# The first adjacency layer as (adj x) W0 with x stationary, and f16 pairs in both adjacency layers

**Trace summary.** One profiled execution on the slowest core, in us unless ns is written; L12 is line 12 of the kernel. 1 busy time (PEld: TensorE's weight loads), 2 busy tenths in 40 slices (PEclk: granted clock), 3 DMA queues, 4 the chain that ended last, 5 costly groups with the idle time before them and its releaser, 6 DMA issues. The chain is left out here.

```text
span 2382.5 us, 50316 instructions
## 1 busy us (share of the span) xinstructions
PE 2248.0 (94%) x18445; PEld 1739.2 (73%) x18445; DVE 1836.7 (77%) x3890; ACT 985.5 (41%) x1095; POOL 262.8 (11%) x102
## 2 busy tenths in 40 slices
PE   8999999899999999999999999799994779999997
PEld 7888888544444444444888888688884779999987
DVE  5888887466666676667666666688886899999998
ACT  4444443300000000001555555200005999999994
POOL 0000000100000000000011111100000015554633
PEclk9999999899999999999999999899996999999998
DMA  6878876100000000101666656233323012221310
GB/s 186 251 244 254 257 244 188 42 10 19 9 18 9 9 18 9 45 0 33 199 197 193 203 186 211 66 91 100 103 88 112 15 59 64 64 82 31 105 37 19
DMA packets 240703, 242.42 MB, mean 102 GB/s; under 512 B 11878, under 2 KB 238504, under 8 KB 240552
## 3 DMA queue, kind: packets, MB, share of 16 engines
q1 hardware_dynamic: 240552, 240.47, 32.8%
HBM read 206.80 MB, written 33.62 MB: 101 GB/s over the span
## 5 line engine op out<-in xcount | busy, mean ns | idle before, releaser
L842 PE MATMUL ps<-S,hi 128*128 128x512 f32 x1984 | 703.9, 398 | 9.2 <-DVE lo L606 9.2
L1012 DVE SCALAR_TENSOR_TENSOR acc<-ps,node,acc 128x256 f32<-128x256 f32 x1024 | 443.6, 479 | 205.8 <-PE ps L1076 199.7
L844 PE MATMUL ps<-S,lo 128*128 128x256 f32 x2048 | 570.7, 281 | 0.0
L1496 PE MATMUL ps<-V,m_pos 128*128 128x130 f16 x4096 | 491.0, 220 | 64.1 <-DVE m_neg L1330 52.1
L1279 ACT ACTIVATE step<-s_bc,s_less 128x1024 int8<-128x1024 f32 x473 | 495.1, 1137 | 11.2 <-DVE m_neg L1330 11.2
L1498 PE MATMUL ps<-V,m_neg 128*128 128x130 f16 x4096 | 490.5, 221 | 0.0
L1496 PEld LDWEIGHTS ps<-V,m_pos 128*128 128x128 fp8e5 x4096 | 401.4, 98 | 77.0 <-DVE m_neg L1330 75.7
L842 PEld LDWEIGHTS ps<-S,hi 128*128 128x128 f32 x1984 | 373.9, 188 | 94.2 <-issue 5.7
L1498 PEld LDWEIGHTS ps<-V,m_neg 128*128 128x128 fp8e5 x4096 | 398.0, 97 | 0.0
L844 PEld LDWEIGHTS ps<-S,lo 128*128 128x128 f32 x2048 | 388.8, 190 | 2.9
L1076 PE MATMUL ps<-w2hi,HT_hi 128*128 128x512 f16 x1024 | 388.1, 379 | 0.0
(11 more groups left out here) (164 smaller groups left out, 1791.0 us busy)
## 6 DMA issues: line engine op xcount, KB each, us to landing
raw<-in_adj_t SPq DMA_DIRECT2D x256, 512.0 KB, 4.6
mask<-m SPq DMA_DIRECT2D x128, 128.0 KB, 2.9
raw<-mask SPq DMA_DIRECT2D x128, 128.0 KB, 2.0
M<-mask SPq DMA_DIRECT2D x32, 512.0 KB, 4.3
x<-xn SPq DMA_DIRECT2D x48, 256.0 KB, 5.4
w2raw<-in_w SPq DMA_DIRECT2D x32, 256.0 KB, 2.9
xr<-x SPq DMA_DIRECT2D x32, 256.0 KB, 4.3
s_bc<-s_rows SPq DMA_DIRECT2D x16, 512.0 KB, 4.2
```

Of the source, the lines that this page charges most:

```text
L842: pe.matmul(ps[:, bank, :], hi[:, k % RING, j, part], S[:, jt, :], start=go, stop=False)
L844: last = pe.matmul(ps[:, bank, 0:D], lo[:, k % RING, j, part], S[:, jt, 0:D], start=False, stop=False)
L1012: dve.scalar_tensor_tensor(acc[:, n], ps[:, n % 8, k * D:(k + 1) * D], node[:, n, ds(2 * q + k, 1)], acc[:, n], ALU.mult, ALU.add).then_in ...
L1496: pe.matmul(ps[:, t, 0:W2], m_pos[:, slot, t // 2, j, part].bitcast(F8), V[:, h, jt, 0].rearrange("p q f -> p (q f)"), start=go, stop=stop)
```

**Starting point.**

| what | value |
| --- | --- |
| median of three runs | 2383.99 us |
| profiled execution, its own time | 2384.3 us |
| span of the profile | 2382.5 us |
| TensorE matmul busy | 2248.0 us (94%) |
| TensorE weight loads busy | 1739.2 us (73%) |
| VectorE busy | 1836.7 us (77%) |
| ScalarE busy | 985.5 us (41%) |
| GpSimd busy | 262.8 us (11%) |
| HBM read, written | 206.80 MB, 33.62 MB |

**Task.**

```python
# layer 0
support = jnp.matmul(x, W)
out = jnp.matmul(adj, support) + b
return jax.nn.relu(out)
# layer 1
node = h @ W1
hw = jnp.einsum('nc,kcf->nkf', h, W2)
x = jnp.einsum('nk,nkf->nf', node, hw)
x = adj @ x
x = x + node @ b
return jax.nn.relu(x)
```

**Modification.** The first adjacency stage absorbs the projection stage. It computes y = adj x for strips of 512 output rows, with 128 x 128 tiles of x stationary (f16 high and low, x scaled by 64) and 512 columns of adj moving (f16 high and low, adj scaled by 64), three products per tile: high-high, high-low, low-high. y comes out transposed, is split into an f16 pair and multiplied with the W0 pair during the next strip. The x rows are loaded and split during the first strip. The W1 product runs in the tail of this stage, and the first two pairs of W2 are loaded and split in it. The quadratic stage loses its setup and its H copy scaled by 1/256 and starts its sum with a plain product. The second adjacency stage keeps its tiling with f16 tiles for fp32r ones. Cut to its core:

```diff
-LOWQ = 256.0
+UP_ADJ = 64.0
+UP_X = 64.0
+UP_W = 256.0
+UP_ACC = 0.125
+SB = 512
+ST = SB // P
+CJ = 2
+C1 = KQ + D
...
+def stage_first(net, x, adj_t, mask, x_new, w0, b0, w1, w1_t, b1, w_a_t, a2):
...
+    S_hi = net.take("X_hi", [P, nt, D], F16)
+    S_lo = net.take("X_lo", [P, nt, D], F16)
+    raw = net.take("raw0", [P, RING, CJ, SB], F32)
+    hi = net.take("hi0", [P, RING, CJ, SB], F16)
+    lo = net.take("lo0", [P, RING, CJ, SB], F16)
...
+            for c in range(RING):
+                load_x(c)
+                load(c)
             sp.dma_start(w_raw[:], w0.rearrange("(c p) f -> p c f", p=P)).then_inc(w_in, 16)
-            load(1)
-            for b in range(2, nb):
-                sp.wait_ge(turned, b - 1)
-                load(b)
-            load_first_strip(net, sp, 0)
+            sp.dma_start(bias_bc[:, 0], b0.rearrange("(a f) -> a f", a=1).broadcast_to([P, D])).then_inc(bias_in, 16)
+            for s in range(NS):
+                for c in range(NC):
+                    g = s * NC + c
+                    if s == 0 and c + RING < NC:
+                        load_x(c + RING)
+                    if g + RING < NS * NC:
+                        load(g + RING)
+                    if c % 2:
+                        store_mask(g // 2)
+                    if c == 11:
+                        at_least(sp, chain, (s - 1) * E + RESID)
+                        sp.dma_start(xr[:], x_rows[s]).then_inc(xr_in, 16)
+                    if c == 15 and s:
+                        keep(s - 1)
...
+            def rows_hi(c):
+                act.wait_ge(x_in[c % RING], 16 * (c // RING + 1))
+                act.activation(S_hi[:, CJ * c:CJ * c + CJ], xs[:, c % RING], ACT.Copy, scale=UP_X).then_inc(s_hi, 1)
+            def split(g):
+                act.wait_ge(raw_ready[g % RING], 16 * (g // RING + 1))
+                at_least(act, pe_done, g + 1 - RING)
+                act.activation(hi[:, g % RING], raw[:, g % RING], ACT.Copy, scale=UP_ADJ).then_inc(hi_ready, 1)
+            def turned_sums(s):
+                act.wait_ge(pe_done, (s + 1) * NC)
+                at_least(act, projected, s * HALVES)
+                act.activation(yt_hi[:], sums(s), ACT.Copy, scale=1.0 / (UP_ADJ * UP_X)).then_inc(y_hi, 1)
...
+            def rows_lo(c):
+                dve.wait_ge(s_hi, c + 1)
+                dve.wait_ge(x_in[c % RING], 16 * (c // RING + 1))
+                part = slice(CJ * c, CJ * c + CJ)
+                dve.scalar_tensor_tensor(S_lo[:, part], xs[:, c % RING], UP_X, S_hi[:, part],
+                                         ALU.mult, ALU.subtract).then_inc(s_lo, 1)
+            def split(g):
+                dve.wait_ge(hi_ready, g + 1)
+                dve.wait_ge(raw_ready[g % RING], 16 * (g // RING + 1))
+                at_least(dve, pe_done, g + 1 - RING)
+                dve.scalar_tensor_tensor(lo[:, g % RING], raw[:, g % RING], UP_ADJ, hi[:, g % RING],
+                                         ALU.mult, ALU.subtract).then_inc(lo_ready, 1)
+            def bytes_of(g):
+                q = g // 2
+                at_least(dve, mask_out[q % 2], 16 * (q // 2))
+                at = g % 2 * CJ
+                dve.tensor_scalar(m8[:, q % 2, :, at:at + CJ], raw[:, g % RING].rearrange("p j (r i) -> p r j i", i=RB),
+                                  0.0, ONE, ALU.is_gt, ALU.mult).then_inc(mask_ready, 1)
+            def turned_sums(s):
+                dve.wait_ge(y_hi, s + 1)
+                at_least(dve, projected, s * HALVES)
+                dve.scalar_tensor_tensor(yt_lo[:], sums(s), 1.0 / (UP_ADJ * UP_X), yt_hi[:],
+                                         ALU.mult, ALU.subtract).then_inc(y_lo, 1)
+            def bias(s):
+                dve.wait_ge(projected, (s + 1) * HALVES)
+                at_least(dve, chain, s * E)
+                if s == 0:
+                    dve.wait_ge(bias_in, 16)
+                dve.scalar_tensor_tensor(y[:], ps[:, 5:7, :].rearrange("p b (t f) -> p (b t) f", f=D), 1.0 / UP_W,
+                                         bias_bc[:].broadcast_to([P, ST, D]), ALU.mult, ALU.add).then_inc(chain, 1)
...
+            def chunk(s, c):
+                g = s * NC + c
+                if s == 0:
+                    pe.wait_ge(s_lo, c + 1)
+                pe.wait_ge(lo_ready, g + 1)
+                if c == 0:
+                    at_least(pe, y_lo, s - 1)
+                for j in range(CJ):
+                    jt = c * CJ + j
+                    for d in range(DC):
+                        cols = slice(d * P, d * P + P)
+                        bank = DC * (s % 2) + d
+                        pairs = ((S_hi, hi), (S_hi, lo), (S_lo, hi))
+                        for i, (a, m) in enumerate(pairs):
+                            last = pe.matmul(ps[:, bank, :], a[:, jt, cols], m[:, g % RING, j],
+                                             start=jt == 0 and i == 0, stop=jt == nt - 1 and i == len(pairs) - 1)
+                last.then_inc(pe_done, 1)
+            def project_strip(s):
+                pe.wait_ge(y_lo, s + 1)
+                pe.wait_ge(wlo_ready, 1)
+                at_least(pe, chain, (s - 1) * E + BIAS)
+                for t in range(ST):
+                    out = ps[:, 5 + t // TB, t % TB * D:t % TB * D + D]
+                    part = slice(t * P, t * P + P)
+                    n = 0
+                    for d in range(DC):
+                        for a, w in ((yt_hi, w_hi), (yt_hi, w_lo), (yt_lo, w_hi)):
+                            last = pe.matmul(out, a[:, d, part], w[:, d], start=n == 0, stop=n == 3 * DC - 1)
+                            n += 1
+                    if t % TB == TB - 1:
+                        last.then_inc(projected, 1)
+            def turn(s):
+                pe.wait_ge(chain, s * E + E)
+                at_least(pe, ht_lo, s * HALVES)
+                if s == 0:
+                    pe.wait_ge(ident_ready, 1)
+                for half in range(HALVES):
+                    for t in range(TB):
+                        for d in range(DC):
+                            at = (t * DC + d) * P
+                            last = pe.transpose(ps[:, (4, 7)[half], at:at + P],
+                                                xn[:, half * TB + t, d * P:d * P + P], net.ident[:])
+                    last.then_inc(turned, 1)
+            def node(n):
+                pe.wait_ge(ht_lo, n // TB + 1)
+                if n < 4:
+                    at_least(pe, node_out, n - 1)
+                elif n < 6:
+                    pe.wait_ge(node_out, n - 1)
+                elif n >= 8:
+                    pe.wait_ge(node_out, n - 3)
+                cols = slice(n * P, n * P + P)
+                m = 0
+                for d in range(DC):
+                    for a, w in ((HT_hi, first_hi), (HT_hi, first_lo), (HT_lo, first_hi)):
+                        last = pe.matmul(ps[:, node_bank(n), 0:C1], a[:, d, cols], w[:, d], start=m == 0,
+                                         stop=m == 3 * DC - 1)
+                        m += 1
+                last.then_inc(nodes, 1)
+            for s in range(NS):
+                for c in range(NC):
+                    chunk(s, c)
+                    if s and c == 4:
+                        project_strip(s - 1)
+                    if s == 2 and c == 6:
+                        pe.wait_ge(wb_in, 32)
+                        pe.wait_ge(ht_lo, HALVES)
+                        for d in range(DC):
+                            last = pe.matmul(ps[:, 7, d * D:d * D + D], w1t_sb[:, d * P:d * P + P], b1_sb[:],
+                                             start=True, stop=True)
+                        last.then_inc(wb, 1)
+                    if s == 3 and c == 6:
+                        pe.wait_ge(rep, 1)
+                        pe.wait_ge(ht_lo, 2 * HALVES)
+                        pe.matmul(ps[:, 7, 0:D], a_rep[:], wat[:], start=True, stop=True).then_inc(vec, 1)
+                    if s and c == 13:
+                        if s == 2:
+                            pe.wait_ge(wb_sb, 1)
+                        if s == 3:
+                            pe.wait_ge(vec_done, 1)
+                        turn(s - 1)
+            pe.wait_ge(f_lo, 1)
+            pe.wait_ge(y_lo, LAST)
+            for n in range(4):
+                node(n)
+            project_strip(LAST)
+            for n in range(4, 13):
+                node(n)
+            turn(LAST)
+            for n in range(13, nt):
+                node(n)
...
-        hi = net.take("hi", [P, RING, JC, RB], F32R)
-        lo = net.take("lo", [P, RING, JC, RB], F32R)
+        hi = net.take("hi", [P, RING, JC, RB], F16)
+        lo = net.take("lo", [P, RING, JC, RB], F16)
...
-        net.S = net.take("S1", [P, net.NT, 2 * D], F32R)
+        net.S = net.take("S1", [P, net.NT, 2 * D], F16)
...
-                    dve.tensor_tensor(lo[:, k % RING], raw[:, k % RING], hi[:, k % RING].bitcast(F32),
```

(185 more changed lines are left out.)

395 lines of the change are left out of this document (155 added, 240 removed).

**Estimate beforehand.** TensorE was taken to bound the kernel: 407 us for 452 ahead of the quadratic loop (45 less), the loop unchanged, 28 us less in the second adjacency layer, giving 2312 us, between 2294 and 2338.

**After the run.** Change in run time: -3.4%.

The changed kernel takes 2301.86 us (2301.54 to 2302.34, four runs) for 2384.03 us: a ratio of 0.9655, 95% interval 0.9643 to 0.9668, 82 us less. 2312 us was forecast, with 2294 to 2338 as its range.

What follows compares the result with a forecast made beforehand.

Steps and rivals of the forecast that it cites:

- The number format: Both adjacency layers: f16 products at 215 ns give 330 us for the first layer's strips; the second loses 28 us.
- The 28 us: Second adjacency layer: 1024 pairs fall from 0.35 to 0.322 us each, 28 us less of 389.
- The projection moved under the strips: First adjacency layer: 46 us of projection give way to an 8 us start and seven strip projections, 18 us together.
- W1 inside the tail: Tail of the first adjacency layer: 192 W1 products (23 us) between its waits, some 31 us in all.
- The first strip: Start of the first adjacency layer: loading x beside adj adds about 10 us, with DMA 0.79 busy at 245 GB/s.
- A boundary 4 us off: Ahead of the quadratic loop: projection, strips, tail and W1 product take 452 us before the change, 407 after.
- The strongest other side: VectorE's byte mask and split lose their rates, 55 us per strip, kernel about 2395 us; slower had chance 0.04.
- its margin was thin: First-layer strips: VectorE needs 30.6 us plus about 10 us of normalization per strip, against 46 us of TensorE.

**Why the prediction was right.**

**Main cause.** The kernel became 82 us faster because TensorE, which is busy nearly throughout the changed stages before and after, gets through the same columns in less time and stops less between stages. The largest part, 51 us, is the number format: the kernel before with nothing changed but f16 for fp32r in both adjacency layers, and enough mask buffers, took 2333 us for 2384. Four steps, each ending in a kernel that was measured, make up the sum; their sizes hold for this order of making them:

| kernel | us | step |
| --- | --- | --- |
| before | 2384 | |
| the kernel before with f16 pairs in both adjacency layers | 2352 | -32 |
| the same with four mask buffers for two in the first layer | 2333 | -19 |
| the changed kernel, but with the W1 product behind its tail | 2316.5 | -17 |
| the changed kernel | 2302 | -14.6 |

**The number format: 50 us (right, one size off).** The prediction said that f16 products of the same columns go quicker than those in fp32r, the 32-bit format of the halves before: 330 us for the first layer's products, where the old ones took about 358, and 28 us less in the second. In the first layer the format alone, with mask buffers enough, took the strips from 368.7 to 341.6 us, 27 us. In the second it took 22.8 us off in the changed kernel, and 22.7 and 24.0 in the two kernels with the old first layer in f16. The 28 us came from dividing a stretch of the first layer by its instructions, and were 5 us too much for the second, since the fp32r pace was not the same in both: in stretches read through the kernel before a pair (one product with the high and one with the low half of adj) mostly started every 0.353 to 0.355 us in the first layer and every 0.349 to 0.351 us in the second, and in f16 every 0.325 us in either. By estimate that is 4 us over 1024 pairs; why fp32r kept two paces is open. That x is now the stationary operand, with fewer weight loads, is not what gave the pace: the old tiling in f16 gives the whole gain (624 instructions start in 100 us for 577 to 579 in fp32r), and the new strips take just as long as the old ones in f16 once the projections in them are taken off.

The weight loads fell from 188 to 98 ns. The Trainium skill, "TensorE: Matmul & The Clock Gate", section "Weight-path perf modes — Fast Weight Load (FWL) and DoubleRow", says that the fast load is on for 128 weights unless the type is FP32. The trace is in keeping with that, as the slower loads are the ones that the profile lists as f32; whether it is the fast load that halved them, no run here shows. The load did not set the old pace by itself: with the low products widened from 256 to 512 columns and the loads unchanged, the kernel before took 2598 us, 105 ns more per pair, where a pace set by loads would have given 80. fp32r cost 22 to 28 ns more per pair than f16, and per added column no more.

**The projection moved under the strips: 17 us (right).** The prediction set the projection stage of 46 us off against a start of 8 us and seven strip projections of 18 us. The first strip product starts at 8.0 us and not at 43.5, and the strips take 359.7 us, which is the 341.6 of the f16 pace without waits and 18 us of projections (seven times 24 products, one every 0.109 us). 35.5 less 18 is 17, the step from the third to the fourth kernel in the table.

**W1 inside the tail: 13 to 15 us (right).** The prediction gave the tail 31 us from the last strip to the quadratic loop, with the W1 products between its waits; it is 29.3, for 43.9 before. When the changed kernel makes its W1 products only behind the last transposes, TensorE waits 2.5 and 7.3 us for the normalization chain, the granted clock falls to 0.50 (1.2 GHz), the loop starts 13.0 us later and the kernel takes 14.6 us longer. In the tail as changed TensorE waits 1.5 us in all and the clock stays at 1.00 (2.4 GHz).

**The first strip: 10 us forecast, 2 came (wrong).** The prediction held that loading x beside adj would stretch the first strip, since 245 GB/s at a DMA share of 0.79 seemed to leave room for 310 at most. That strip ran at 355 to 373 GB/s, at a share of 1.03 to 1.05, and TensorE did not wait. Longer rows were not the reason: with adj read in rows of 1 KB as before, the first strip still ran at 359 GB/s and the kernel took 1.5 us more. The step that failed is the division of a rate by its share, as if a share of 1 were the ceiling. The Trainium skill, "DMA: Bandwidth & Descriptors", section "Why small descriptors are slow (HBM only)", says that packing small descriptors together is worth it only at 256 bytes or less; that rows of 1 KB and 2 KB ran alike here (359 and 355 GB/s) is in keeping with it. Only the first ten products came at half the pace, one every 0.43 us, which cost 2 us; the profile lists a granted clock of 1.00 for them, and what slowed them is not shown.

**A boundary 4 us off.** The prediction took 452 us as the end of the W1 product before; the quadratic loop starts at 456.1. So 45 us were forecast up to that loop and 59 came: 8 from the first strip, 4 from the boundary and 2 from the tail. With 23 for 28 in the second layer this makes 82 us for 72: the sum missed by 10 us because misses of 14 and 5 us went opposite ways.

**The strongest other side (wrong in this case).** The prediction feared that VectorE's split and mask would slow down on the new views and that the kernel would then take 2395 us. That did not happen: 1218 and 686 ns for 1222 and 688, and VectorE was busy 82 to 83 us in 100. But the warning that its margin was thin points at what the experiments found. With the old first layer in f16, TensorE's pace outran the mask stores: with two mask buffers VectorE waited 24.9 us in 200 for a free one, the adj loads, which the program issues on the same queue behind those stores, came late (ScalarE waited 71.1 us for them), and TensorE stood still for 5% of the layer, so that its strips took 359.7 us and not 341.6. Four buffers brought 18.6 us; starting the transposes a chunk later brought 1.1 us and only moved the wait to the low half of adj. The changed kernel has two buffers of 256 KB each, as many bytes as the four of 128 KB, and TensorE ran through. Whether its buffers alone do this, or the longer strips with half as many normalization chains help, was not tried apart.

**What to carry to other kernels.**

When the busiest engine gets quicker, look for the next thing that has just enough slack: here a store buffer on another engine took back 18.6 us of a 27 us gain until it was doubled, and the wait showed on three engines before its cause was found. Independent products placed inside the tail of a stage are worth the waits that they fill and the granted clock that they keep. A rate at a DMA share below one must not be divided by that share to get a ceiling.

**What the runs showed of the hardware.**

- The profile's DMA share has no ceiling at 1 and is not in proportion to the rate: 257 GB/s at a share of 0.82 in the middle strips, 355 at 1.03 in the first, where x comes in too, and 359 at 1.08 there with adj in rows of 1 KB.
- fp32r products cost an excess that did not grow with their columns: a pair of 512 and 256 columns started every 0.353 us for 0.325 in f16, a pair of 512 and 512 every 0.454 for 0.432, and the 256 columns more cost 105 ns, for 109 in f16.
- With waits of 2.5 and 7.3 us in the tail, the granted clock was 0.50 right behind the second, and the W1 products there started every 0.24 us, later ones at 1.00 every 0.12.
